# A two-layer block on one core: keys turned by DMA, the value product made transposed, the softmax division moved to the last addition, and TensorE's order changed, in the attention stage

## The chip, the cores and the metric

The kernel runs on one core of one Trainium2 chip. The metric is the device time of one launch in microseconds (us), the median of the runs. Engines are named as in the profile: PE is TensorE, PEld its weight loads, DVE is VectorE, ACT is ScalarE, POOL is GpSimd, SP is SyncE, which only issues DMAs.

## The reference

Input x is 32 sequences of 100 rows of 512 numbers, the context is 32 sequences of 361 rows of 512. Two layers follow. Layer 0 adds a summary of the context and then a mixture of 16 experts. Layer 1 adds an attention over the context and the own rows, and then a gated network with block-quantized weights. Only the attention is touched by the change:

```python
q = jnp.einsum('bsd,ed->bse', x, wq)
k_new = jnp.einsum('bsd,ed->bse', x, wk)
v_new = jnp.einsum('bsd,ed->bse', x, wv)
k = jnp.concatenate([k_cache, k_new], axis=1)
v = jnp.concatenate([v_cache, v_new], axis=1)
scores = jnp.einsum('bqd,bkd->bqk', q, k) * scale
attn = jax.nn.softmax(scores, axis=-1)
out = jnp.einsum('bqk,bkd->bqd', attn, v)
return jnp.einsum('bqd,ed->bqe', out, wo)
```

Here x is layer-normalized, both caches are the context, and the caller does x + tanh(g_xattn[1]) * result.

## The kernel before

One core does everything in five stages, one behind the other: summary, routing, experts, attention, quantized network. Each stage is a block of five instruction streams (one an engine) written by hand and tied by semaphores; the stages do not overlap. Matrices are split in two bf16 halves, a high one and the rest (HI, LO), and each product is made of three bf16 products (PAIRS). ScalarE copies a result out of PSUM as the high half, VectorE (for the context's values GpSimd) subtracts it to get the low half.

The attention stage handles one of 32 batches (sequences) at a time, in eight groups of four (NB = 4, GR = 8). `repeat` runs a body `part` once for a group. In a group the projections to q and to the new keys are made for four batches at once (`project`, 96 matmuls of 400 columns), at the end of the group before. Per batch TensorE makes the scores (`KT` and `nkT` against `qT`), the new values (`new_values`), the turned context keys (`turn_keys`, 12 f32 transposes into two PSUM banks that ScalarE and VectorE empty into `KT`), the turned probabilities (into `pT`), the value product (12 matmuls, weights `pT`, moving `V` or `Vn`), the turned attended rows (`turn_attended`, from `o` into `oT`) and the output projection (`output`, in two halves).

VectorE prepares the rows of batch b + 5 at the end of its part for batch b (`norm`): it adds two gathered expert rows (`fetched`, gathered by GpSimd in `fetch`) to `xin`, takes mean and variance, and norms them with a factor from GpSimd. SP stores the merged rows (x2), loads the next ones into the same buffer when the store is complete, loads the residual rows back, and stores the result (x3). ScalarE's queue loads the context into `arow` (variable `crow`), divides by the softmax sum while it copies the value product out (`o`), and makes the high halves of `V`.

What sets the order is thus the order in which each stream is written, and the waits in it. The lines of interest are 1488 and 1489 (low halves of V), 1502 (gather), 1538 and 1650 (key halves), 1633 to 1644 (merge, statistics, norm), 1696 (maximum), 1738 (row turns), 1748 (key turns), 1762 (projection), 1772 (new values), 1782 (turn of the attended rows), 1793 (output), 1820 (scores), 1846 (probabilities), 1864 (value product).

## Time and profile before

| | |
|---|---|
| median of 3 runs | 2319.0 us (2317.67 to 2322.78) |
| profiled execution | 2317.3 us, span 2315.6 us |
| mean granted TensorE clock | 0.951 of full speed |
| PE busy | 2058.2 us, 89% of the span |
| DVE busy | 1501.2 us, 65% |
| POOL busy | 796.2 us, 34% |
| ACT busy | 636.3 us, 27% |
| attention stage | about 873.6 to 1485.1 us of the span |

Busy times are sums over the whole program, in which the stages have different limits; a share of them says nothing about one stage. The stage's bounds are the first DMA issue of the attention stage and the first instruction of the stage behind it. In a timeline a matmul's busy time contains the drain of the last one, so that two neighbouring pieces overlap; what a piece costs TensorE is the distance from its start to the next start.

### The profile page before, as it was taken

The numbers are of one execution on the slowest core, as the hardware profiler recorded it, in microseconds if no ns is written. First come the engines' busy times: TensorE is split into PE (matmuls) and PEld (weight loads), VectorE is DVE, ScalarE is ACT, GpSimd is POOL, SyncE is SP. The second block draws the span as 40 slices with busy tenths as digits, with TensorE's granted clock in tenths as the row PEclk, the third lists the DMA queues.
The fourth block names the chain that finished last, engine by engine and source line by source line (L and its number), as shares of the span: only waits on it lengthen the run. The fifth ranks groups of instructions, "written<-read, shape, count | busy, mean of one in ns | idle before, by whom it ended". The sixth has DMA issues, their size and how long they took to land. (4 is left out here: it accounts for less than half of the span.)

```text
span 2315.6 us, 34846 instructions
## 1 busy us (share of the span) xinstructions
PE 2058.2 (89%) x11663; PEld 1139.5 (49%) x11663; DVE 1501.2 (65%) x2526; ACT 636.3 (27%) x1213; POOL 796.2 (34%) x598
## 2 busy tenths in 40 slices
PE   6872898899799993899999999599999999999998
PEld 1221545555477772566666666344444444444443
DVE  8967665763278873555555654267777777777774
ACT  1112122312166651444444443211111111111111
POOL 4544444342023332333334431133333333333332
PEclk9985899999899996999999999799999999999999
DMA  8736233112378764333334422123323323323322
GB/s 280 242 128 237 79 131 105 68 63 70 102 238 257 253 200 121 99 110 105 106 112 125 136 92 74 51 41 69 64 59 68 72 63 67 67 56 72 68 59 55
DMA packets 266029, 258.30 MB, mean 112 GB/s; under 512 B 152486, under 2 KB 177062, under 8 KB 265968
## 3 DMA queue, kind: packets, MB, share of 16 engines
q1 hardware_dynamic: 243280, 212.33, 31.7%
q10 hardware_dynamic: 12544, 23.66, 3.2%
q0 software_dynamic: 10144, 21.53, 3.0%
q8 instruction: 35, 0.57, 0.1%
q14 instruction: 26, 0.21, 0.0%
HBM read 166.68 MB, written 62.70 MB: 99 GB/s over the span
## 5 line engine op out<-in xcount | busy, mean ns | idle before, releaser
L2113 PE MATMUL bank<-gateT,xqT 128*128 128x512 bf16 x1200 | 279.8, 383 | 35.4 <-DMA xqT<-mxb 20.4
L2125 PE MATMUL bank<-downT,mhT 128*128 128x512 bf16 x1200 | 269.8, 382 | 6.6 <-DMA mhT<-hb 6.6
L2113 PE MATMUL bank<-upT,xqT 128*128 128x512 bf16 x1200 | 275.7, 379 | 0.0
L2113 PEld LDWEIGHTS bank<-gateT,xqT 128*128 128x128 bf16 x1200 | 116.3, 99 | 186.1 <-DVE hraw L2065 24.1
L1994 POOL TENSOR_TENSOR hq<-hr,hscale 128x1024 f32<-128x1024 f32 x50 | 95.5, 1911 | 288.2 <-DVE hr L2075 288.2
L2125 PEld LDWEIGHTS bank<-downT,mhT 128*128 128x128 bf16 x1200 | 118.0, 98 | 150.6 <-DMA mhT<-hb 7.1
L2113 PEld LDWEIGHTS bank<-upT,xqT 128*128 128x128 bf16 x1200 | 117.6, 98 | 142.2 <-issue 1.0
L2065 DVE TENSOR_TENSOR hraw<-mact,bank 128x512 f32<-128x512 f32 x100 | 68.3, 683 | 180.6 <-ACT mact L2028 180.6
L2024 ACT ACTIVATE hb<-hq 128x1024 bf16<-128x1024 f32 x50 | 52.8, 1057 | 439.4 <-POOL hq L1994 439.4
L1762 PE MATMUL bank<-xgT,wT 128*128 128x400 bf16 x768 | 132.7, 335 | 1.3 <-DVE xgT L1656 1.3
L1330 PE MATMUL bank<-xsT,gu 128*128 128x256 bf16 (+1 forms) x1152 | 130.5, 275 | 1.0 <-DVE xsT L1254 0.8
L1997 POOL TENSOR_TENSOR hb<-hq,hb 128x1024 bf16<-128x1024 f32 x50 | 106.6, 2133 | 61.0 <-ACT hb L2024 61.0
L1330 PEld LDWEIGHTS bank<-xsT,gu 128*128 128x128 bf16 (+1 forms) x1152 | 117.0, 107 | 17.0 <-issue 6.3
L942 PE MATMUL bank<-xT,gs 128*128 128x384 bf16 (+3 forms) x720 | 114.7, 312 | 9.8 <-DVE hs L770 8.8
L942 PE MATMUL bank<-xT,us 128*128 128x384 bf16 (+3 forms) x720 | 111.3, 306 | 0.0
L958 PE MATMUL bank<-ds_,hsT 128*128 128x512 bf16 (+1 forms) x450 | 105.4, 386 | 0.0
L396 PE MATMUL bank<-crow,wcol 128*4 128x512 f32 (+1 forms) x192 | 93.2, 638 | 11.5 <-DVE wcol L332 11.5
L1762 PEld LDWEIGHTS bank<-xgT,wT 128*128 128x128 bf16 x768 | 75.5, 98 | 56.2 <-issue 1.6
L458 POOL TENSOR_SCALAR arstd<-amv 100x1 f32<-100x1 f32 x32 | 7.4, 230 | 271.1 <-DVE amv L1639 271.1
L700 ACT ACTIVATE sg<-bank 128x384 f32<-128x384 f32 (+3 forms) x60 | 26.1, 436 | 268.6 <-PE bank L942 268.6
L1793 PE MATMUL bank<-wT,oT 128*100 128x512 bf16 x384 | 96.2, 388 | 3.6 <-ACT oT L1568 3.6
L1488 POOL TENSOR_TENSOR V<-arow,V 128x1024 bf16<-128x1024 f32 x32 | 68.9, 2152 | 84.4 <-ACT V L1562 83.6
(259 smaller groups left out, 3795.0 us busy)
## 6 DMA issues: line engine op xcount, KB each, us to landing
crow<-in_ctx SPq DMA_DIRECT2D x32, 512.0 KB, 5.4
arow<-in_ctx ACTq DMA_DIRECT2D x32, 512.0 KB, 3.9
gu_raw<-in_L_ffn_w_gate SPq DMA_DIRECT2D x16, 704.0 KB
gu_raw<-in_L_ffn_w_up SPq DMA_DIRECT2D x16, 704.0 KB
slots_d<-zeros SPq DMA_DIRECT2D x4, 2048.0 KB, 13.6
xs<-slots_d SPq DMA_DIRECT2D x16, 512.0 KB
down_raw<-in_L_ffn_w_down SPq DMA_DIRECT2D x16, 512.0 KB
eout_d<-eo SPq DMA_DIRECT2D x32, 256.0 KB, 2.1
```

Source lines behind the costliest of these rows:

```text
L396: ins = pe.matmul(bank[0][0:4, :], wcol[0:rows, r, m, :], crow[m][0:rows, r, :], start=m == 0 and r == 0, stop=m == 3 and r == 2)
L942: ins = pe.matmul(bank[2 * (q % 2) + v][0:rows_, 0:tn * P].rearrange("r (t q) -> r t q", q=P), w_[:, w, c, i0:i0 + rows_], xT[:, t0:t0 + t ...
L958: ins = pe.matmul(bank[4 + j % 3][:, :], hT[0:rows_, a, c, j * P:(j + 1) * P], ds_[0:rows_, w, c, :], start=n == 0, stop=n == 17)
L1330: ins = pe.matmul(bank[(k + m) % 2][0:rows, u * CAP:(u + 1) * CAP], gu[k][:, w, u, c, i0:i0 + rows], xsT[k][:, a, c, :], start=n == 0, sto ...
L1488: pool.tensor_tensor(V[:, LO, 0:2, :], crow[k][:, 0:2, :], V[:, HI, 0:2, :], ALU.subtract)
L1762: ins = pe.matmul(bank[(3, 5)[q % 2]][:, 0:NB * S], wT[:, h, c, w, (q % DC) * P:(q % DC + 1) * P], xgT[:, a, c, :], start=n == 0, stop=n = ...
L1793: ins = pe.matmul(bank[7][0:S, :], oT[:, a, c, :], wT[:, h, c, WO, :], start=c == 0 and n == 0, stop=c == DC - 1 and n == 2, skip_group_ch ...
L1994: pool.tensor_tensor(blocks(hq[j][:, :]), blocks(hr[:, :]), wide(hscale[:, :], MXB), ALU.mult).then_inc(hdq_done, 1)
L1997: pool.tensor_tensor(hb[j][:, LO, :], hq[j][:, :], hb[j][:, HI, :], ALU.subtract).then_inc(hq_lo, 1)
L2065: dve.tensor_tensor(hraw[:, v * D:(v + 1) * D], act_g[v][:, :], bank[2 + v][:, :], ALU.mult).then_inc(h_done, 1)
L2113: ins = pe.matmul(bank[2 * u + v][:, :], xqT[k][:, a, c, :], w[:, h, c, i0:i0 + D], start=n == 0, stop=n == 11)
L2125: ins = pe.matmul(bank[6 + k][:, :].rearrange("p (r q) -> p r q", r=4), hT[j][:, a, c, :], downT[:, h, 2 * j + c // 4:16:4, c % 4, :], sta ...
```

## The change

The change rewrites the attention stage.

1. The keys are no longer turned by TensorE. SP issues three transposing DMAs a batch that read the bf16 halves of `V` and write `KT`, which is padded to 368 columns and still single. `V` is doubled and its layout changed; its halves are made in three pieces.
2. The value product is made transposed: weights are 128 columns of `V` or `Vn`, moving is `pT`, 48 matmuls of 100 columns. Its result is `oT` at once; `o` and its turn are gone.
3. The division by the softmax sum moves from ScalarE's copy into the last addition, through `grinv`, the reciprocal times the gain.
4. The order on TensorE becomes: value product of batch b - 1, scores of b, output of b - 1, one batch of row turns, probabilities of b, new values of b + 1. On VectorE the merge and statistics of batch b + 5 (`gathered`) now stand between the maximum and the probabilities. The row buffers `xin`, `xn` and `pick` go from four to two, `xres` from two to one, `xgT` from one to two. The context loads move from ScalarE's queue to SP's. Bodies are unrolled by two.

```diff
-        V = sb("V", [P, 2, 3, D], BF16)
+        V = [sb(f"V{k}", [P, 3, 2, D], BF16) for k in range(2)]
-        KT = sb("KT", [P, 2, DC, CTX], BF16)
-        xin = [sb(f"xin{k}", [S, D]) for k in range(NB)]
-        pick = [sb(f"apick{k}", [S, 4], U32) for k in range(NB)]
+        KT = sb("KT", [P, 2, DC, KPAD], BF16)
+        xin = [sb(f"xin{k}", [S, D]) for k in range(2)]
+        pick = [sb(f"apick{k}", [S, 4], U32) for k in range(2)]
...
+                def turn_keys(b, k):
+                    if beyond(b, 1):
+                        sp.wait_ge(s_ps, b)
+                        apart(sp)
+                    for r, (t0, rows) in enumerate(KR):
+                        sp.wait_ge(v_lo, b * 3 + r + 1)
+                        apart(sp)
+                        sp.dma_start_transpose(
+                            KT[:, :, :, t0:t0 + rows].rearrange("p h c s -> p (h c) s"),
+                            V[k][0:rows, r, :, :].rearrange("p h d -> p (h d)")).then_inc(kT_in, 16)
...
+                for n in range(AHEAD):
+                    send_x2(n, n % 2)
+                    next_xin(n, n % 2)
+                    if n == 1:
+                        turn_keys(0, 0)
+                        load_ctx(2, 0)
...
+                        if not (last_of(t, GR) and i == NB - 1):
+                            turn_keys(b + 1, 1 - k)
+                        if inside(b + 3, B):
+                            load_ctx(b + 3, 1 - k)
+                        if beyond(b, 1):
+                            sp.wait_ge(x3_done, b)
+                            apart(sp)
+                            sp.dma_start(x3_d[bass.ds(b * S - S, S), :], xres[:, :]).then_inc(x3_out, 16)
+                        if normed(t, i):
+                            send_x2(b + AHEAD, 1 - k)
+                        if beyond(b, 1):
+                            sp.wait_ge(x3_out, b * 16)
+                            apart(sp)
+                            sp.wait_ge(x2_out[k], dma_count(b, k))
+                            apart(sp)
+                            sp.dma_start(xres[:, :], x2_d[bass.ds(b * S, S), :]).then_inc(xres_in, 16)
+                        if normed(t, i, 2):
+                            next_xin(b + AHEAD, 1 - k)
...
+                fetch(0, 0)
+                fetch(1, 1)
+                for n in range(AHEAD):
                     norm(n)
-                fetch(1, 0)
-                values(0, 0)
-                norm(NB)
-                fetch(1, 1)
+                    if n + 2 < AHEAD + 1:
+                        fetch(n + 2, n % 2)
+                    if n == 1:
+                        values(0, 0)
...
+                        if not (last_of(t, GR) and i == NB - 1):
+                            if beyond(b, 1):
+                                act.wait_ge(oT_ps, b)
+                                act.wait_ge(kT_in, b * 48)
+                            values_hi(b + 1, 1 - k)
...
+                def inverse(b, k):
+                    dve.wait_ge(exp_done, b + 1)
+                    dve.reciprocal(rinv[:, k:k + 1], esum[:, k:k + 1]).then_inc(rinv_done, 1)
+                    dve.wait_ge(rinv_done, b + 1)
+                    st.did(dve.tensor_scalar(grinv[:, k:k + 1], rinv[:, k:k + 1], gains[0:S, 1:2], None, ALU.mult))
...
+                def attend(b, k):
+                    pe.wait_ge(pT_hi, b + 1)
+                    pe.wait_ge(pT_lo, b + 1)
+                    pe.wait_ge(v_lo, b * 3 + 3)
+                    pe.wait_ge(vn_lo, b + 1)
                     if beyond(b, 1):
                         pe.wait_ge(oT_lo, b)
                     for c in range(DC):
+                        n = 0
+                        for r, (_, rows) in enumerate(VC):
+                            for a, h in ((HI, HI), (LO, HI), (HI, LO)):
+                                cols = slice(c * P, (c + 1) * P)
+                                keys = Vn[k][:, h, cols] if r == 3 else V[k][0:rows, r, h, cols]
+                                ins = pe.matmul(bank[1][:, c * S:(c + 1) * S], keys, pT[0:rows, a, r, :],
+                                                start=n == 0, stop=n == 11)
+                                n += 1
                     ins.then_inc(oT_ps, 1)
```

TensorE, before, from the probabilities of one batch to the key turns behind the next scores; `bank` is a PSUM bank, `arow` the context, the shape is that of the result:

```order
L1846 MATMUL bank<-ident,prob 128x100 x2
L1846 MATMUL bank<-ident,prob 105x100 x2
L1793 MATMUL bank<-wT,oT 100x512 x6
L1864 MATMUL bank<-V,pT 100x512 x9
L1864 MATMUL bank<-Vn,pT 100x512 x3
L1820 MATMUL bank<-KT,qT 100x361 x12
L1820 MATMUL bank<-nkT,qT 100x100 x12
L1738 MATMUL bank<-ident,axn 128x100 x8
L1782 MATMUL bank<-ident,o 128x100 x4
L1772 MATMUL bank<-wT,xgT 100x512 x12
L1748 MATMUL bank<-ident,arow 128x128 x2
L1748 MATMUL bank<-ident,arow 128x105
```

TensorE, after, from the last quarter of one value product to the first quarter of the next (each quarter is a pair of rows such as the first two):

```order
L1782 MATMUL bank<-pT,V 128x100 x9
L1782 MATMUL bank<-pT,Vn 128x100 x3
L1796 MATMUL bank<-KT,qT 100x361 x12
L1796 MATMUL bank<-nkT,qT 100x100 x12
L1809 MATMUL bank<-wT,oT 100x512 x12
L1738 MATMUL bank<-ident,axn 128x100 x4
L1820 MATMUL bank<-ident,prob 128x100 x2
L1820 MATMUL bank<-ident,prob 105x100 x2
L1764 MATMUL bank<-wT,xgT 100x512 x12
```

The key turns and the turn of the attended rows are gone, the output is in one piece, and the value product stands right ahead of the next scores.

VectorE, before, one batch from its maximum on:

```order
L1696 TENSOR_REDUCE anmax<-bank 100x1
L1699 TENSOR_SCALAR anmax<-anmax 100x1
L1656 TENSOR_TENSOR xgT<-bank,xgT 128x4x100 x2
L1674 TENSOR_TENSOR oT<-bank,oT 128x400
L1669 TENSOR_TENSOR Vn<-bank,Vn 100x512
L1650 TENSOR_TENSOR KT<-bank,KT 128x361 x4
L1713 RECIPROCAL arinv<-aesum 100x1
L1715 TENSOR_TENSOR pT<-bank,pT 128x200
L1717 TENSOR_TENSOR pT<-bank,pT 105x200
L1680 SCALAR_TENSOR_TENSOR xres<-bank,gains,xres 100x512
L1633 SCALAR_TENSOR_TENSOR xin<-fetched,apick,xin 100x512 x2
L1637 BN_STATS astats<-xin 100x6
```

VectorE, after, the same stretch:

```order
L1702 TENSOR_REDUCE anmax<-bank 100x1
L1705 TENSOR_SCALAR anmax<-anmax 100x1
L1632 SCALAR_TENSOR_TENSOR xin<-fetched,apick,xin 100x512 x2
L1636 BN_STATS astats<-xin 100x6
L1638 BN_AGGR amv<-astats 100x2
L1681 SCALAR_TENSOR_TENSOR xres<-bank,grinv,xres 100x512
L1673 RECIPROCAL arinv<-aesum 100x1
L1675 TENSOR_SCALAR grinv<-arinv,gains 100x1
L1650 TENSOR_TENSOR xgT<-bank,xgT 128x4x100
L1715 TENSOR_TENSOR pT<-bank,pT 128x200
L1717 TENSOR_TENSOR pT<-bank,pT 105x200
L1645 TENSOR_SCALAR axn<-xin,amv,arstd 100x512
```

The merge of the rows, its statistics and the addition now stand ahead of the two probability halves; the key halves are gone.

SP, before, one batch of stores and loads:

```order
L1447 DMA x_d<-xin 100x512
L1437 DMA xin<-xs_d 100x512
L1438 DMA apick<-pick_d 100x4
L1466 DMA x_d<-xres 100x512
L1441 DMA xres<-x_d 100x512
```

SP, after, one batch:

```order
L1461 DMA_TRANSPOSE KT<-V 128x8x128 x2
L1461 DMA_TRANSPOSE KT<-V 128x8x112
L1450 DMA arow<-in_ctx 128x2x512
L1452 DMA arow<-in_ctx 105x512
L1487 DMA x_d<-xres 100x512
L1440 DMA x_d<-xin 100x512
L1495 DMA xres<-x_d 100x512
L1434 DMA xin<-xs_d 100x512
L1435 DMA apick<-pick_d 100x4
```

Three transposes and two context loads have come onto SP's queue, ahead of the stores and loads of each batch.

## Rows read from the trace of the kernel before

**Rows 1.** Windows: stretch, length, busy (instructions) of each engine, clock, DMA share, GB/s

```profile
1091.31:1104.05 12.74, 12.61 (x82) 8.37 (x81) 8.11 (x18) 5.96 (x13) 6.37 (x6) 1.00 0.53 163
...
1078.57:1147.32 68.75, 68.06 (x434) 44.31 (x433) 38.91 (x81) 29.44 (x64) 25.60 (x24) 1.00 0.38 114
```

**Rows 2.** Timeline of TensorE, one batch: start, busy us, engine, line, operation

```profile
1019.96 2.12 PE L1864 MATMUL bank<-V,pT 128*100 128x512 bf16 x9
...
1022.56 2.02 PE L1820 MATMUL bank<-KT,qT 128*100 128x361 bf16 x12
1024.41 0.72 PE L1820 MATMUL bank<-nkT,qT 128*100 128x100 bf16 x12
1024.97 0.53 PE L1782 MATMUL bank<-ident,o 100*128 100x100 f32 x4
1025.33 2.75 PE L1772 MATMUL bank<-wT,xgT 128*100 128x512 bf16 x12
1027.93 0.79 PE L1748 MATMUL bank<-ident,arow 128*128 128x128 f32 x6
...
1030.75 0.52 PE L1846 MATMUL bank<-ident,prob 100*128 100x100 f32 x4
1031.11 1.46 PE L1793 MATMUL bank<-wT,oT 128*100 128x512 bf16 x6
1032.70 2.12 PE L1864 MATMUL bank<-V,pT 128*100 128x512 bf16 x9
```

**Rows 3.** Timeline of TensorE: a projection and what follows it

```profile
1057.60 16.40 PE L1762 MATMUL bank<-xgT,wT 128*128 128x400 bf16 x96
1073.84 0.52 PE L1846 MATMUL bank<-ident,prob 100*128 100x100 f32 x4
```

**Rows 4.** Groups by line in the attention stage: busy us, mean ns of one

```profile
L1633 DVE SCALAR_TENSOR_TENSOR xin<-fetched,apick,xin 100x512 f32<-100x512 f32 x58 | 43.3, 747 | 17.3 <-DMA fetched<-eout_d,apick 16.3
...
L1489 POOL TENSOR_TENSOR V<-arow,V 105x512 bf16<-105x512 f32 x32 | 37.1, 1159 | 0.0
...
L1637 DVE BATCH_NORM_STATS2 astats<-xin 100x6 f32<-100x512 f32 x32 | 22.2, 695 | 1.1
...
L1717 DVE TENSOR_TENSOR pT<-bank,pT 105x200 bf16<-105x200 f32 x32 | 11.3, 354 | 0.0
```

**Rows 5.** Timeline of one batch: maximum on VectorE, read-out of the sum on ScalarE

```profile
1093.91 0.64 DVE L1696 TENSOR_REDUCE anmax<-bank 100x1 f32<-100x461 f32 x1 [0.27 <-PE bank L1820]
...
1095.32 0.19 ACT L1585 ACTIVATION_READ_ACCUMULATOR prob<-bank,anmax 100x1 f32 x1
```

**Rows 6.** Line 1502, the gather: duration in ns and landing in us, min/median/max

```profile
L1502 POOL DMA_INDIRECT fetched<-eout_d,apick x58: 1069/1118/1346, 877.7 to 1382.5; - x58
...
DMA to landing us min/median/max: 3.7/4.4/9.5
```

**Rows 7.** Transposing DMAs of 128x1024 bf16, last stage: issue in ns, landing

```profile
L1935 SPq DMA_TRANSPOSE mhT<-hb x50: 1231/1232/1243, 1529.2 to 2297.9; - x50
...
DMA to landing us min/median/max: 3.0/3.1/4.1
```

**Rows 8.** SP's own waits: us in total, times, longest

```profile
SPq L1437 <- DMA x_d<-xin: 84.4, 28, 4.5
```

**Rows 9.** Timeline of the stage's start: first merge, first, second and fifth scores

```profile
888.81 1.54 DVE L1633 SCALAR_TENSOR_TENSOR xin<-fetched,apick,xin 100x512 f32<-100x512 f32 x2 [16.30 <-DMA fetched<-eout_d,apick]
...
932.79 2.01 PE L1820 MATMUL bank<-KT,qT 128*100 128x361 bf16 x12
...
953.57 2.14 PE L1820 MATMUL bank<-KT,qT 128*100 128x361 bf16 x12
...
1009.82 2.01 PE L1820 MATMUL bank<-KT,qT 128*100 128x361 bf16 x12
```

**Rows 10.** Page, DMA share in 40 slices of the span, tenths

```profile
DMA  8736233112378764333334422123323323323322
```

**Rows 11.** Window with two transposing DMAs (columns as in the first group)

```profile
1560.40:1565.80 5.40, 5.40 (x27) 2.45 (x25) 4.67 (x7) 0.42 (x1) 2.13 (x1) 1.00 0.53 99
```

493 lines of the change are left out of this document (208 added, 285 removed).

## The prediction

> **What bounds the kernel now.** I read the windows of one group of four batches first. In a group of 68.75 us TensorE is busy for 68.06 at full clock [rows 1]. The order of TensorE's own work [rows 2, 3] then shows that this is no artefact of modelled ends: each piece starts where the one before it runs out, and a batch without a projection repeats after 12.74 us. So in the attention stage only what shortens TensorE's row of work, or puts a wait into it, moves the end. The other stages are untouched. The rest of the profile matters for what comes next: the DMA share is 0.53 in a batch without projection and 0.38 over the group [rows 1], VectorE is busy for 8.11 of 12.74 us.
>
> **The TensorE ledger of a batch, from start to start** [rows 2]. Value product 2.60 (1019.96 to 1022.56); scores 1.85 + 0.56 = 2.41; turning the attended rows 0.36; new values 2.60 (12 matmuls of 512 columns, 0.217 each); output projection also 12 such, so 2.60, of which each half is 1.30. From 1027.93 to 1030.75 stand the 12 key transposes and one half: 2.82 - 1.30 = 1.52 for the keys with their waits. Turning the probabilities 0.36; then the second half and a wait on the copies of pT: the next batch begins at 1032.70, so 1.59 - 1.30 = 0.29. Eight row turns come in two of four batches: as the other turns, 0.09 each, 0.36 a batch over the group. The projection is 16.24, once a group [rows 3].
>
> **Removed.** Keys 1.52, attended turn 0.36, the last wait 0.29: 2.17 a batch. The eight key halves leave ScalarE and VectorE, where they hold nobody up beyond those waits.
>
> **The value product, transposed.** 12 matmuls of 512 columns become 48 of 100 columns, each with its own load of 128 weight columns. The nearest row is the score against new keys: bf16, 100 moving columns, a load of 100 columns each, 12 in 0.56 us, 0.0467 each [rows 2]. 48 x 0.0467 = 2.24 us, which is 0.36 less than now. From below: 512 columns in 0.217 give 0.042 per 100, 2.03 us. From above: a transpose of 100 f32 columns, 0.09 [rows 2], 4.32 us. I take 2.24, since type and size are those of the nearest row. "TensorE: Matmul & The Clock Gate" of the Trainium skill (Back-to-back issue gap) speaks against this: it gives about 81 ns for each load-and-matmul pair of 128 columns in a stream, which would make the product 3.9 us; this trace's 46.7 ns for 100 columns disagrees.
>
> So TensorE's bare batch is 2.24 + 2.41 + 2.60 + 0.36 + 0.36 + 2.60 = 10.57 us, and 26.8 with a projection.
>
> **What can now be late.** I walk one batch from S, the end of its score, when the maximum can start.
> VectorE, in its new order: maximum and scaling 0.87 (0.64 of it [rows 5], then as far as the scaling); the merge and statistics of batch b+5, now ahead of the probabilities: 2 x 0.747 + 0.695 + about 0.3 of aggregation and waits = 2.5; the addition, of the merge's form, 0.75; reciprocal and gain about 0.4; a row half about 0.6; two pT halves of 0.354, overlapping, 0.6 [rows 4]. With the gaps between them pT is ready at S + 5.9. ScalarE has the exponential ready some 1.6 after S (max starts 1093.91, exponential and read-out end at 1095.5 [rows 5]), before the turn at S + 2.8. TensorE would be at the product at S + 5.8 (2.60 + 0.36 + 0.36 + 2.60, less the overlap at its start). So VectorE's chain ends there last, by 0.1 to 0.2: product and next score add 4.65, the drain and the semaphore 0.2, period about 10.8. Any late input of the merge is a direct stall. Its gather is issued by GpSimd near S + 6.4 of the batch before and lands 4.4 later, 3.7 at best and 9.5 at worst [rows 6]: just in time.
> Keys: a transposing DMA costs SP 1.23 us to issue and lands 3.1 after [rows 7]. ScalarE makes the three high halves of V before S; GpSimd follows with 1.159 each [rows 4], starting about S - 1.1, so done at S + 2.4. Three issues end near S + 3.8, and the keys are in at S + 6 to 7; TensorE wants them at S + 8.2. Behind the transposes on SP stand the context load, two stores, the residual and the next row load. SP waits for the store of batch b+5 (sent at S + 6.6) before that load: 84.4 us in 28 waits, 3.0 each, at most 4.5 [rows 8]. It is free at S + 10.7 to 12.2, up to 1.4 later than the next score ends, which still leaves the keys about in time.
> DMA work: the two transposes in 5.4 us at share 0.53 took 1.43 each of all engines [rows 11]; three (368 of 384 rows) make 4.1. With 0.53 x 12.74 = 6.7 of today, or 0.38 x 17.2 = 6.5 on average, a batch holds 10.6 us of DMA work and lasts 10.8. That is nearly full; the batch with a projection drains it. "Advanced Engine Details and Errata" of the Trainium skill (X-Bar Transpose (TRN2)) says that such transposes go as fast as plain DMAs; at this group's rate (114 GB/s at 0.38) that would be 2.5 us, and the batch would hold 9.1. The trace here shows the slower rate.
> For late gathers and keys I allow 0.4 us: **period 11.2**, with 26.9 for one with a projection. From below 10.6, if all is in time; from above 13.0, the first rival below.
>
> **The start of the stage gets longer.** Today all four row loads and gathers go out at once; first merge 888.81, first score 932.79, second 953.57, fifth 1009.82 [rows 9]. Now there are two row buffers, and GpSimd issues gather n+2 ahead of the norm of n+1. So each further row costs: store to next load 3.3, load and landing about 3, two gather issues 2 x 1.12 + 0.3 [rows 6], norm 1.4: 10 us. The first row is normed near 892 (merge, statistics and norm behind a merge at 888.8 or a little sooner); three more 922; V of batch 0 on GpSimd, its transposes and a context load on SP in between add 5, the merge of batch 4 ahead of the last row half 4: projection at about 931. Its evictions on VectorE stand behind the norm of batch 4, 5 us more. Score 0 near 953, 20 later. But batch 0 now takes 11 to 12 (table load included) where it took 20.8, since today its keys and V wait there. Score 1 comes at about 965: **+12**, between +6 and +17.
>
> **Sum.** Between the second score and the last group stand 20 intervals without projection (2, then 6 x 3) and 7 with: today 56.25 (953.57 to 1009.82) + 6 x 68.75 = 468.75. After: 20 x 11.2 + 7 x 26.9 = 412.3, so -56.4. Last group, no rows to prepare: 3 x (12.74 - 10.2) = -7.6. Tail, without eviction and turn of the attended rows: -2. Start +12. Total -54.0. Against the profiled execution's 2317.3 that is 2263; the median of the three runs is 1.7 higher: **2265 us**.
>
> **Rivals.**
> *The DMA engines bind.* For: 10.6 us of work in 10.8, and no slice of the whole profile holds a share above 0.8 [rows 10]. At 0.8 a batch lasts 13: 20 x 1.8 = +36 on the sum, 2301. Against: a single microsecond can be at 1, and the projection gives slack. Chance 0.17, with milder forms from 2285 on.
> *The product is dearer*, because loads of 128 columns do not hide behind 100 moving ones. At 0.09 per pair +2.08 x 32 = 67, 2332; break-even at 0.082. Against: the 0.0467 row. By the rule of the Trainium skill named above the pair would stand about at that break-even. Chance 0.08, a third of it slower.
> *Keys too late, slower than before.* If three transposes on one queue do not overlap but land one after the other, beginning about a microsecond after S: at the median 3.1 they are in at S + 10.3, a period of 12.9 and 2299; the period at which nothing is gained is 13.9, reached at 3.4 each; at 4.1, the longest landing [rows 7], it is 15.9 and 2359. For: three in a row behind other loads, never seen so here, and a single KT buffer. Against: SP's issues are 1.23 and landings 3.1, so two in flight overlap. Chance 0.10.
> *Everything in time*: 20 x 10.6 and +6, under 2247. Chance 0.03.
>
> **The numbers.** The forecast, 2247 to 2285, has 0.62. Range 2247 to 2308 leaves out about 0.2. A measurement here tells 0.2%, some 5 us, from no change: faster 0.85, same 0.02, slower 0.13.
>
> **What would show it.** Product: 48 matmuls from start to start in 2.2 us, not 3.9. Period 10.8 to 11.5; the idle time ahead of it released by pT, that ahead of the score by KT. First projection near 931, score 0 near 953. DMA share 0.65 to 0.7 over a group. Transposes landing in 3 to 5 us. I am wrong if a wait on KT of over 3 us stands in every batch, if the gather holds VectorE's maximum-to-pT chain by 2 us or more, or if the start costs over 25.

## The result and the profile after

The changed kernel takes 2298.4 us (median, 2294.88 to 2300.01), the kernel before 2318.4 beside it: ratio 0.9913, 95% interval 0.9897 to 0.9929. It is faster by 20 us where 54 were forecast, inside the range (2247 to 2308) and far from the number. The profiled execution took 2294.9 us, its span is 2293.2. Its page answers to the table of before and to [rows 10]:

```profile
PE 1986.6 (87%) x12303; PEld 1114.5 (49%) x12303; DVE 1458.3 (64%) x2430; ACT 572.5 (25%) x1085; POOL 801.6 (35%) x632
...
DMA  9746242212177773466776665223332332223322
```

TensorE has 72 us less work, and only 22 us of that reached the end of the profile. The timeline of TensorE over one batch (start, busy, engine, line, operation; in brackets idle time ahead and what ended it), beside [rows 2]:

```profile
1158.68 0.56 PE L1782 MATMUL bank<-pT,V 128*128 128x100 bf16 x9 [1.14 <-DVE pT L1717]
...
1160.83 2.01 PE L1796 MATMUL bank<-KT,qT 128*100 128x361 bf16 x12
1162.67 0.72 PE L1796 MATMUL bank<-nkT,qT 128*100 128x100 bf16 x12
1163.23 2.76 PE L1809 MATMUL bank<-wT,oT 128*100 128x512 bf16 x12
1165.82 0.51 PE L1738 MATMUL bank<-ident,axn 100*128 100x100 f32 x4
1166.16 0.52 PE L1820 MATMUL bank<-ident,prob 100*128 100x100 f32 x4
1166.52 2.75 PE L1764 MATMUL bank<-wT,xgT 128*100 128x512 bf16 x12
1170.33 0.56 PE L1782 MATMUL bank<-pT,V 128*128 128x100 bf16 x9 [1.06 <-DVE pT L1717]
```

The 48 product matmuls take 2.15 us from start to start. All pieces add up to 10.5 us; the batch takes 11.65, and the difference is a wait on `pT`. Three batches in a row, then a whole group (columns as in [rows 1]):

```profile
1149.09:1160.83 11.74, 10.60 (x109) 7.83 (x106) 7.84 (x15) 4.36 (x10) 6.46 (x7) 1.00 0.62 144
1160.83:1172.48 11.65, 10.59 (x108) 7.83 (x106) 7.49 (x15) 4.35 (x10) 6.47 (x7) 1.00 0.80 186
1172.48:1187.05 14.57, 11.99 (x109) 9.22 (x106) 6.86 (x15) 4.35 (x10) 6.70 (x7) 0.88 0.89 206
...
1018.75:1085.62 66.87, 60.48 (x517) 41.84 (x515) 33.17 (x68) 21.44 (x48) 26.20 (x28) 0.97 0.67 164
```

The pattern repeats in four of the seven groups: two batches of 11.0 to 12.0, then a third of 13.4 to 14.9; in the other three the third is 11.3 to 11.8. Over the stretch of the forecast's sum (second score to the start of the last group) 20 intervals without a projection take 12.11 us in the mean, 7 with one 29.21, together 446.6 us; the forecast had 11.2, 26.9 and 412.3. That is 34 us too much. It is about the whole miss, which is 32 us between the profiled executions. 18 of the 34 lie in the 20 intervals and 16 in the 7. The waits from 966 to 1420 us, first the engines', then SP's own (us in total, times, longest):

```profile
DVE xin L1632 <- DMA fetched<-eout_d,apick: 27.0, 18, 3.5
PE bank L1782 <- DVE pT L1717: 16.1, 12, 2.6
...
POOL fetched L1531 <- DMA apick<-pick_d: 11.0, 7, 2.0
PE bank L1782 <- issue: 9.4, 9, 2.2
PE bank L1752 <- DVE xgT L1650: 6.0, 3, 3.5
...
PE bank L1796 <- DMA KT<-V: 2.7, 2, 1.9
```

```profile
SPq L54 <- DMA x_d<-xres: 124.7, 27, 6.9
...
SPq L54 <- DMA x_d<-xin: 16.4, 16, 3.2
```

Keys are nearly in time. Gathered rows are not, and SP stands 4.6 us a time at the store of the result (x3) that it has just sent, since the single residual buffer can't be loaded before. The "issue" row is waits ahead of the value product for which the profile names nothing. With all its rows together, those ahead of the projection too, TensorE stands 37.6 us in this stretch; in the kernel before it stood 2.5.

**Where the 34 us are.** Work, waits and the clock add up. For each kernel I take from the length of the stretch TensorE's waits and the time lost to a lower granted clock (the sum of 1 minus the clock over windows of 2 us, an estimate). What is left is the work, 396 to 402 us in the changed kernel and in every variant of it below. The forecast's bare row gives the same, 20 x 10.57 + 7 x 26.8 = 399 us, and the forecast allowed 13 on top. The changed kernel has 37.6 us of waits and about 10 us of lost clock. The lost clock is none in the kernel before, and the forecast had no term for it.

SP's timeline shows one round:

```profile
1164.99 4.23 SPq L1461 DMA_TRANSPOSE KT<-V  x3
1169.44 0.41 SPq L1450 DMA_DIRECT2D arow<-in_ctx  x1
1170.05 0.33 SPq L1452 DMA_DIRECT2D arow<-in_ctx  x1
1170.64 0.31 SPq L1487 DMA_DIRECT2D x_d<-xres  x1
1171.20 0.31 SPq L1440 DMA_DIRECT2D x_d<-xin  x1
1177.38 0.31 SPq L1495 DMA_DIRECT2D xres<-x_d  x1
...
1179.13 4.29 SPq L1461 DMA_TRANSPOSE KT<-V  x3
```

14.1 us from transposes to transposes, 6.2 of them between the store of x2 and the residual load. SP's own waits of the kernel before, in the same window from 966 to 1420 us:

```profile
SPq L1466 <- DVE xres L1680: 194.3, 22, 21.9
SPq L1441 <- DMA x_d<-xres: 74.6, 26, 3.6
SPq L1437 <- DMA x_d<-xin: 68.6, 22, 4.5
```

There SP stood at its two stores 143.2 us in all, as long as now (141.1). But it had 194.3 us of slack at VectorE's addition. Three transposes and two context loads, 5.6 us of issues a batch (1164.99 to 1170.64 above), and a shorter batch have used that slack up.

VectorE in the same batch, from its maximum to the probabilities:

```profile
1163.43 0.64 DVE L1702 TENSOR_REDUCE anmax<-bank 100x1 f32<-100x461 f32 x1 [1.29 <-PE bank L1796]
...
1164.69 2.17 DVE L1632 SCALAR_TENSOR_TENSOR xin<-fetched,apick,xin 100x512 f32<-100x512 f32 x2 [0.43 <-DMA fetched<-eout_d,apick]
1166.89 0.69 DVE L1636 BATCH_NORM_STATS2 astats<-xin 100x6 f32<-100x512 f32 x1
...
1167.88 0.75 DVE L1681 SCALAR_TENSOR_TENSOR xres<-bank,grinv,xres 100x512 f32<-100x512 f32 x1
...
1169.62 0.36 DVE L1717 TENSOR_TENSOR pT<-bank,pT 105x200 bf16<-105x200 f32 x1
```

`pT` is ready 6.55 us after S, the end of the score, not 5.9. The merge takes 2.17 us instead of 1.5 while GpSimd subtracts beside it, and it has waited 0.43 for its rows.

### The profile page after: what moved, and what is told of

The parts are those of the page before. It is cut to its first block and busy times, and to the rows that moved or that the text cites. A ratio compares the mean times of both kernels' runs of the same rounds, so it can differ in the third digit from the quotient of the medians.

```text
span 2293.2 us, 35908 instructions
## 1 busy us (share of the span) xinstructions
PE 1986.6 (87%) x12303; PEld 1114.5 (49%) x12303; DVE 1458.3 (64%) x2430; ACT 572.5 (25%) x1085; POOL 801.6 (35%) x632
## 5 line engine op out<-in xcount | busy, mean ns | idle before, releaser
L1520 POOL TENSOR_TENSOR V<-arow,V 128x512 bf16<-128x512 f32 (+1 forms) x96 | 109.6, 1168 | 197.0 <-ACT V L1576 197.0
L2000 ACT ACTIVATE hb<-hq 128x1024 bf16<-128x1024 f32 x50 | 52.8, 1057 | 439.8 <-POOL hq L1970 439.8
L1782 PE MATMUL bank<-pT,V 128*128 128x100 bf16 (+1 forms) x1152 | 72.2, 210 | 27.8 <-DVE pT L1717 16.1
L942 PEld LDWEIGHTS bank<-xT,gs 128*128 128x128 bf16 (+1 forms) x720 | 71.5, 103 | 48.2 <-issue 15.4
```

The lines of the kernel that those rows point to most:

```text
L942: ins = pe.matmul(bank[2 * (q % 2) + v][0:rows_, 0:tn * P].rearrange("r (t q) -> r t q", q=P), w_[:, w, c, i0:i0 + rows_], xT[:, t0:t0 + t ...
L1520: pool.tensor_tensor(V[k][0:rows, r, LO, :], crow[k][0:rows, r, :], V[k][0:rows, r, HI, :], ALU.subtract).then_inc(v_lo, 1)
```

## The experiments

Times are medians, the ratio is to the kernel before, run beside. "Spacing" is the mean of the 20 intervals without a projection / of the 7 with one (changed kernel: 12.11 / 29.21), read from the profiled execution. The letters A to H name the rival explanations; each is stated in the expectations, A and B in that of run 1, C in 5, D and E in 9, F in 13, G in 14, H in 17. "Lost clock" is the estimate above.

**1. Merge late.** VectorE's `gathered` goes behind the `pT` halves, and `norm` behind the low half of the new values.

```diff
-                        if normed(t, i):
-                            gathered(b + AHEAD, 1 - k)
...
                         if normed(t, i):
-                            norm(b + AHEAD, 1 - k)
+                            gathered(b + AHEAD, 1 - k)
                         if not (last_of(t, GR) and i == NB - 1):
                             new_values_lo(b + 1, 1 - k)
+                        if normed(t, i):
+                            norm(b + AHEAD, 1 - k)
```

> On VectorE the merge and statistics of batch b+5 move from between the maximum and the probability halves to behind those halves; everything else is as in the changed kernel. Theory A (VectorE's chain from maximum to pT is what TensorE waits for, because the merge in it is slow and its gather late): pT is ready before TensorE arrives, batches without a projection go from about 12.2 to 10.6 to 10.9 us, those with one from 29.2 to 27, and 20 x 1.4 + 7 x 2.2 = 43 us go: 2255, between 2250 and 2272. Theory B (the DMA engines are full, keys and gathers late whatever VectorE does): the idle time moves in front of the scores, released by KT, batches stay at 12 us or more, the time stays above 2285.

Measured 2295.1 us, 0.9906 (0.9889 to 0.9922); spacing 12.20 / 28.96. The batch behind a projection takes 10.43 us, TensorE's own pace, the next 12.1 to 14.1, the third 11.9 to 14.5. The time is B's, the mechanism is not: TensorE waited 3.0 us for keys. A new wait has come:

```profile
DVE xres L1681 <- DMA xres<-x_d: 85.4, 19, 5.6
```

**2. GpSimd's V low halves short** (8 of 512 columns; the low values are left out otherwise).

```diff
-    V[k][0:rows, r, LO, :]
+    V[k][0:rows, r, LO, 0:8]
```

> GpSimd makes the low halves of V for 8 of 512 columns only, from batch 2 on (the rest keeps old values, so that part of the computation is left out); all DMAs and waits stay. Theory A1 (the merge is slow because it runs beside GpSimd's three subtractions): the two merge instructions go from 2.2 to 2.5 us back to 1.53 for both, pT is ready 0.7 to 1.0 us sooner, the time falls by 15 to 25 us, to 2273 to 2284. Theory A2 (only the late gather counts) and B (DMA full): under 6 us fall, 2292 or more.

Measured 2300.9 us, 0.9926 (0.9910 to 0.9943); spacing 12.68 / 29.01. The merge is at 752 ns each again (937 in the mean in the changed kernel) as A1 said, and nothing is gained: the first batch is shorter (10.4 to 10.8), the third is 13.8 to 16.5.

**3. Small transposes** (16 rows by 128 columns, so keys are those of the first batches).

```diff
+    sp.dma_start_transpose(KT[:, 0, 0:1, t0:t0 + 16], V[k][0:16, r, 0, 0:P]).then_inc(kT_in, 16)
```

> From batch 2 on each transposing DMA moves 16 x 128 elements instead of 128 x 1024, so that part of the keys is left out; order, waits and counts stay. Some 4 us of DMA work a batch are gone. Theory B (DMA engines full): all stalls go, batches without projection at 10.6, the time about 2255. Theory A: gathers land after 4.4 instead of 6.2 us, which takes their wait out of VectorE's chain (27 us in 18 waits, most of it), but the merge still runs beside GpSimd: 2278 to 2288.

Measured 2279.2 us, 0.9837 (0.9821 to 0.9854); spacing 11.71 / 28.30: A's number. From 1000 to 1400 us the DMA share is 0.40 (0.67 in the changed kernel, 0.38 before), and still TensorE waits 31.9 us, SP 106.6 us at the stores of x3, and gathers land in 5.7 us. So the share by itself isn't what holds the kernel.

**4. No gathers in the loop** (the merge adds old rows).

```diff
-                                fetch(b + AHEAD + 1, k)
```

> The gathers behind the sixth are left out (the merge adds old rows), with their waits; the transposes and other DMAs stay. Theory A2 (a late gather holds VectorE's chain): its 27 us of waits go and with them 15 to 27 us of time, 2272 to 2284. Theory A1 (the merge beside GpSimd is the larger part): the merge, now always starting early, always overlaps the subtractions, at most 12 us fall, 2286 or more. Theory B: 400 KB of 2.7 MB of DMA work a batch are gone, some 5 us fall at most.

Measured 2267.6 us, 0.9787 (0.9771 to 0.9804); spacing 11.47 / 27.26.

This is below the range of every theory. It takes out the wait for gathered rows itself, together with their bytes, so it doesn't tell the two apart. In 3 and 4 the lost clock is under 2 us. A floor of 11.4 to 11.7 us stays. The next four ask whether it is SP's round or the bytes.

**5. Two residual buffers.** `xn` becomes single to make room.

```diff
-        xres = sb("xres", [S, D])
+        xres = [sb(f"xres{k}", [S, D]) for k in range(2)]
...
-                            sp.wait_ge(x3_out, b * 16)
+                                sp.wait_ge(x3_out[k], dma_count(b, k) - 16)
```

> Change beside the changed kernel: the residual rows get two buffers that take turns (room for the second comes from the normalised rows, which need one buffer only, since their turn always comes before the next are made). SyncE then no longer waits for the store of x3 that it has just sent before it loads the next residual; everything else is as in the changed kernel, every byte is still moved. Theory C (SyncE's one serial queue sets a cycle of 13 to 14 us for a batch, where TensorE's own is 10.6, and 31 waits for the x3 store, 4.4 us each, are its largest part): the cycle from one batch's first key transpose to the next's falls to 10.5 to 11.5 us, VectorE's wait for gathered rows (27.0 us over 18 times) falls under 10 us, and the time is 2270 to 2282 us, against 2298.4 of the changed kernel. Theory B (the DMA engines, 0.80 to 0.89 busy in these batches, can't deliver faster, whoever issues): the same waits come back at the stores of x2 and at the gathers, and the time stays within 0.3% of the changed kernel, 2292 to 2304 us.

Measured 2293.3 us, 0.9902 (0.9885 to 0.9918); spacing 12.09 / 28.81. Theory C, in this form, is refuted, and the number is B's. SP's wait at the store of x3 was replaced by one of the same size at the store of x2, 124.2 us over 25 times, and the wait for gathered rows grew to 32.6 us over 19 times.

**6. Context loads on ScalarE's queue.**

```diff
-                            load_ctx(b + 3, 1 - k)
+                            act.wait_ge(v_lo, b * 3 + 6)
+                            act.dma_start(crow[1 - k][:, 0:2, :], ...)
```

> Change beside the changed kernel: the two context loads of a batch are issued by ScalarE behind its last copy of the batch, and no longer by SyncE; the same bytes. SyncE's queue loses two issues, 1.2 us from the first of them to the x3 store (1156.15 to 1157.38). Theory C (SyncE's serial queue is the limit): its cycle of 13 to 14 us shortens by about 1.2 us, in some 20 batches outside the projections, so the time is 2275 to 2288 us. Theory B (the DMA engines are full): the same 2298 us within 0.3%, and the waits of SyncE for its stores grow by as much as the issues left free.

Measured 2326.0 us, 1.0043 (1.0020 to 1.0066), neither's number. The ten runs lie between 2313.4 and 2341.5, and the profile is of the shortest; its spacing is 13.00 / 29.55. SP's waits at its stores of x2 rose from 16.4 to 62.4 us and those of x3 fell from 124.7 to 81.0: 143.4 in all against 141.1. TensorE waited 16.2 us over 8 times for keys. A second queue took issues from SP and freed no time at the stores. The context now also goes out at another moment, behind ScalarE's last copy; why the kernel is this much slower is open.

**7. Both of these.** The edits of 5 and 6 together.

> Change beside the changed kernel: both of the two before, two residual buffers and the context loads on ScalarE's queue. Theory C: SyncE's cycle falls under TensorE's 10.6 us, batches without a projection take 10.6 to 11.3 us, and the time is 2255 to 2272 us. Theory B: batches stay at 12 us and more with the DMA engines at 0.8 to 0.9, and the time is 2290 to 2304 us. If the residual's wait is the whole of it, this kernel equals the one with two residual buffers alone within 4 us.

Measured 2323.2 us, 1.0047 (1.0024 to 1.0070), with runs from 2317.7 to 2335.1; slower than both ranges. Within that scatter it equals 6, so the second residual buffer mends nothing of it.

**8. Small context loads** (two of 32 KB, 64 instead of 722 KB a batch; the expectation's "600 KB" is off, the profile lists 512 and 210).

```diff
-                            load_ctx(b + 3, 1 - k)
+                            for c in range(2):
+                                sp.dma_start(crow[1 - k][0:16, c, :], row[0:16, :]).then_inc(crow_in[1 - k], 16)
```

> Change beside the changed kernel: from the fourth batch on each of the two context loads brings 16 rows (32 KB) instead of the whole context of a batch (600 KB in the two), so the values are those of an earlier batch; all issues, waits and conversions stay. It takes bytes from the DMA engines and nothing from SyncE's queue. The share of the context in a batch's DMA work is an estimate from the bytes: 600 KB of some 2.2 MB. Theory B (the DMA engines are the limit): the share in the batches falls from 0.80 to 0.89 to about 0.6, the waits go, and the time is 2262 to 2275 us. Theory C (the serial queue with waits for its own stores): the stores land somewhat sooner, perhaps by 1 us of 4.4 each, and the time is 2280 to 2292 us.

Measured 2271.4 us, 0.9801 (0.9784 to 0.9817); spacing 11.57 / 27.35, with 11.65 or 11.74 repeated to the hundredth. It is B's number. TensorE's waits fell from 37.6 to 23.0 us and the lost clock from 10 to none, together the 24 us by which the stretch is shorter. The window from 1000 to 1400 us of this run has a DMA share of 0.55, against 0.67 in the changed kernel:

```profile
1000.00:1400.00 400.00, 378.74 (x3279) 261.58 (x3278) 219.12 (x424) 136.80 (x306) 156.36 (x167) 1.00 0.55 126
```

The same stores, on the same queue, with the same waits written, now cost SP 51.2 us (x3) and 33.1 (x2), 84.3 where they cost 141.1. Beside experiment 3, which has the lower share (0.40) and 106.6 us at x3, this points to the bytes issued right ahead of a store, and not to the mean share, as what lengthens its landing.

**9. Merge late and small context.** The edits of 1 and 8 together.

> Change beside the changed kernel: VectorE's merge of gathered rows behind the probability halves (as in the run with the merge late) together with context loads of 32 KB (as in the run with the small context, so the values are those of an earlier batch). Theory D (two limits that take turns: VectorE's order, merge ahead of the probability halves, gives a floor of 11.7 us for a batch; the loop around the one buffer for gathered rows, merge, statistics, GpSimd's two issues, landing 6 to 8 us under DMA load, gives 12 to 14 us. Either alone hides the gain of removing the other): each of the two gave 2295 and 2271 us alone, together batches fall from 11.7 to 10.4 to 10.8 us, 22 of them, and the time is 2243 to 2256 us. Rival E (the merge's place is worth nothing, the floor of 11.7 us is something else): the time is that of the small context alone, 2267 to 2275 us.

Measured 2289.9 us, 0.9884 (0.9868 to 0.9901); spacing 12.06 / 29.12. Neither D's number nor E's: the late merge made the small context's kernel 18 us slower. VectorE waited 80.3 us over 19 times for the residual, and SP 57.2 us for the normalised rows. SP loads the residual behind the store of x2, that store waits for the norm, and the norm has moved behind the merge: this wait does not need the bytes.

**10. Gathers ahead of the inverse root** on GpSimd.

```diff
-                            norm(b + AHEAD)
                             if normed(t, i, 1):
                                 fetch(b + AHEAD + 1, k)
+                            norm(b + AHEAD)
```

VectorE halves the new values ahead of its `norm` as well.

> Change beside the changed kernel: GpSimd issues the two gathers for the next rows as soon as VectorE's merge has freed their buffer, and takes the inverse root behind them (before it stood ahead of them); VectorE halves the new values before it normalises. Every byte and every operation stays. In the changed kernel the merge ended at 1166.86 and the first gather was issued at 1169.36; without statistics and root between them it can go at about 1167.3, 2.0 us sooner. Theory D (the loop around the one buffer for gathered rows sets the slow batches): VectorE's wait for gathered rows (27.0 us over 18 times) falls under 8 us, batches of 14.6 us become 11.7 to 12.6, and the time is 2276 to 2287 us. Theory B (bytes in flight are the limit): the gathers, issued 2 us sooner, land 2 us later after issue, and the time stays at 2292 to 2304 us.

Measured 2318.0 us, 1.0002 (0.9991 to 1.0013); spacing 12.81 / 30.14. Worse than the changed kernel, and outside both ranges: GpSimd now stands at the picks (107.7 us over 18 times, at most 8.0) with the root queued behind, the norm waits for the root (63.5 us), SP's store for the norm (58.5 us), and the next picks for that store. Read from the order of the streams, waits of three engines close into a ring.

**11. Late merge, gathers first, residual early.** Two residual buffers, residual load ahead of the store of x2, and:

```diff
-                    sp.wait_ge(xn_done, n + 1)
+                    sp.wait_ge(x2_done, n + 1)
                     apart(sp)
                     sp.dma_start(x2_d[bass.ds(n * S, S), :], xin[k][:, :]).then_inc(x2_out[k], 16)
```

> A version with the whole computation, built on the changed kernel by order alone: VectorE merges behind the probability halves, GpSimd issues gathers ahead of the inverse root, one buffer of normalised rows and two of residual rows, SyncE loads the residual ahead of the store of x2, and that store waits for the merge and no longer for the normalisation. Theory D: the gather's loop is merge 1.5 us, issue 0.5 + 2.6 us, landing 6.2 us, so about 10.8 us, near TensorE's 10.45 us; batches 10.4 to 11.5 us, groups 58.5 to 61 us, time 2250 to 2268 us. Theory B (bytes): the three batches and the projection still take 65 us and the time is 2288 to 2300 us.

Measured 2346.0 us, 1.0126 (1.0109 to 1.0143), the slowest of all and outside both ranges. GpSimd waits for the merge (176.2 us) ahead of the root, VectorE stands at the norm (68.6 us), and its half of the attended rows, queued behind, comes late for TensorE's output: in one batch that half ends at 1183.50, and the output starts at 1183.60, after 3.45 us of standing.

**12. The kernel before with small context loads.** The edit of 8, on ScalarE's queue where that kernel has them.

> The kernel before, with the same cut of the context loads as in the run with the small context: 16 rows of 2 KB in each of the two loads from the third batch on, so the values are those of an earlier batch. It asks whether the kernel before was already held by transfers. Its batches of 12.74 us had a DMA share of 0.53. Theory D (the limit by transfers is new with the change, by the three transposing transfers and the shorter batch): 2311 to 2325 us, no change from 2318. Theory that the same limit held before: 2290 to 2305 us.

Measured 2318.3 us, 1.0003 (0.9994 to 1.0013). The same cut is worth nothing there and 27 us after the change: the limit is new, as D said.

The remaining six are orders of the same work. **13. Residual early**, as 11, but GpSimd in the changed kernel's order.

```diff
-                        if normed(t, i):
-                            send_x2(b + AHEAD, 1 - k)
...
                             sp.dma_start(xres[k][:, :], x2_d[bass.ds(b * S, S), :]).then_inc(xres_in[k], 16)
+                        if normed(t, i):
+                            send_x2(b + AHEAD, 1 - k)
```

> A version with the whole computation, by order alone: VectorE merges behind the probability halves (as in the run with the merge late), but now two residual buffers, the residual loaded ahead of the store of x2, and that store waits for the merge and not for the normalisation; GpSimd in the changed kernel's order. Theory F (with the merge late SyncE waits for the normalised rows, 58.2 us over 27 times, before it loads the residual that VectorE's addition needs ahead of the probability halves, 85.4 us over 19 times; that wait ate the 1.2 us a batch that the later merge gives): the wait for the residual goes, batches take 10.4 to 11.6 us, and the time is 2258 to 2280 us. Theory B (bytes): the transfers hold it at 2290 to 2300 us all the same, with the wait moved to the gathers.

Measured 2293.2 us, 0.9886 (0.9869 to 0.9902); spacing 12.29 / 29.60: B's number, though the wait did not go to the gathers (1.6 us). The stretch is 6 us longer than the changed kernel's, the start of the stage 5 us shorter (second score at 961.93, not 966.97), and the lost clock is 20 us, twice the changed kernel's. The residual's wait fell from 85.4 to 17.9 us; now SP waits for the store of x2, 136.7 us over 24 times, and TensorE for keys, 31.0 us over 13:

```profile
1174.38 0.31 SPq L1441 DMA_DIRECT2D x_d<-xin  x1
1181.59 0.29 SPq L1435 DMA_DIRECT2D xin<-xs_d  x1
1182.15 0.29 SPq L1436 DMA_DIRECT2D apick<-pick_d  x1
1182.68 4.09 SPq L1464 DMA_TRANSPOSE KT<-V  x3
```

**14. Context loads last** in SP's round of the changed kernel.

```diff
-                            load_ctx(b + 3, 1 - k)
...
                             next_xin(b + AHEAD, 1 - k)
+                            load_ctx(b + 3, 1 - k)
```

> The changed kernel with one edit: SyncE issues the two context loads of a batch last, behind the loads of x2's rows, and no longer between the key transposes and the store of x3; the same bytes and issues. In the changed kernel the context (722 KB, issued at 1169.44 and 1170.05) and the two gathers (1169.36 to 1171.95) went out together, and the gathered rows arrived 6.2 us behind the second issue. Theory G (the gathers and the small transfers of SyncE's loop lose to the context's burst beside them, so its place is what counts): landing of the gathers 4 to 5 us, VectorE's wait for them (27.0 us) under 10 us, SyncE's wait for the x3 store (124.7 us over 27 times) under 60 us, the time 2268 to 2284 us. Theory B (the sum of the bytes counts): the context's burst hits other transfers, the keys' transposes first, and the time is 2292 to 2306 us.

Measured 2306.9 us, 0.9956 (0.9942 to 0.9970); spacing 13.08 / 28.20. G is refuted and B's range missed by 1 us. The gathers' wait went (4.2 us; they land in 5.0), the x3 stores' fell to 66.6 us, both as G said, and the keys' came (31.3 us over 12): the context now goes out right ahead of the transposes. Here the place of the burst decided only whom it hits.

**15. Orders of 13 and 14 together; 16. two residual buffers with 14.**

> A version with the whole computation: the residual-early order with the late merge and the context loads last. Theories F and G together: batches at TensorE's own pace, 10.4 to 10.9 us, projections about 26.5 us, the time 2242 to 2262 us. If only F holds, as the run with the residual early; if only bytes count, 2290 to 2300 us.

> The run with two residual buffers (2293.3 us) with the context loads last in SyncE's order; merge in the changed kernel's place. Theory G: waits for gathered rows go, batches stand at the floor that the merge's place gives, 11.65 to 11.75 us, and the time is 2266 to 2278 us, like the small context's 2271. Theory B: 2288 to 2298 us.

Measured 2297.4 us, 0.9915 (0.9898 to 0.9931), and 2307.1, 0.9958 (0.9946 to 0.9971). Nothing is gained on 13 or 14: TensorE waits for keys 36.8 and 31.8 us. The first is "only bytes count", the second is slower than both its ranges.

**17. Wait deferred.** On top of 13, SP waits for the store of x2 one batch later.

```diff
                             turn_keys(b + 1, 1 - k)
+                        if beyond(b, 1) and normed(t, i, 1):
+                            next_xin(b - 1 + AHEAD, k)
...
-                        if normed(t, i, 2):
-                            next_xin(b + AHEAD, 1 - k)
```

> The run with the residual early with one move: SyncE's wait for the store of x2, and the loads of the next rows and picks behind it, stand behind the next batch's key transposes and no longer ahead of them. Whole computation, the same issues and bytes. In the run with the residual early SyncE stood 7.2 us at that wait (1174.38 to 1181.59) and its next key transposes went out at 1182.68; 24 such waits were 136.7 us, and TensorE waited 31.0 us over 13 times for keys. Theory H (it is a wait for a transfer just sent, anywhere in SyncE's one queue, that costs; the orders tried so far only moved it from one store to the other): the key transposes leave as soon as scores end, no completion is waited for that was not issued a batch earlier, batches 10.4 to 11.3 us, projections 27 to 28 us, the time 2252 to 2272 us. Theory B (the sum of the bytes): the landing times stretch instead, batches stay at 12 to 15 us and the time at 2288 to 2300 us.

Measured 2281.9 us, 0.9852 (0.9836 to 0.9869); spacing 11.80 / 29.50. From 2293.2 by one wait's place. The number lies between H's range and B's: SP's waits at stores no longer show among its waits, and the residual is late instead, 53.2 us over 16 times. It was issued at 1165.14:

```profile
1171.20 0.75 DVE L1686 SCALAR_TENSOR_TENSOR xres<-bank,grinv,xres 100x512 f32<-100x512 f32 x1 [4.12 <-DMA xres<-x_d]
```

**18. All such waits early.** On top of 17, the residual load stands ahead of the key transposes, and the picks, with a semaphore of their own, right behind the store of x2.

```diff
+                        if beyond(b, 1):
+                            if beyond(b, 2):
+                                sp.wait_ge(x3_out[k], dma_count(b, k) - 16)
+                            sp.dma_start(xres[k][:, :], x2_d[bass.ds(b * S, S), :]).then_inc(xres_in[k], 16)
                         if not (last_of(t, GR) and i == NB - 1):
                             turn_keys(b + 1, 1 - k)
...
                             send_x2(b + AHEAD, 1 - k)
+                        if normed(t, i, 2):
+                            load_pick(b + AHEAD + 2, 1 - k)
```

> The run with the wait deferred, whole computation, with two more moves on SyncE's queue: the residual load goes out ahead of the key transposes, into the time in which SyncE stood idle for the scores (in the run with the wait deferred it was issued at 1165.14 and its rows were there at 1171.2, 6 us later, while VectorE stood 4.12 us), and the picks get a count of their own and are loaded right behind the store of x2 (GpSimd waited for them 43.2 us over 19 times). The same issues and bytes. Theory H (waits for transfers just sent set the pace): VectorE's wait for the residual (53.2 us over 16 times) and GpSimd's for the picks go under 10 us each, batches 10.4 to 11.3 us, projections 27 to 28.5 us, the time 2252 to 2268 us. Theory B (the sum of the bytes): the waits move to keys and gathers, with the share of the DMA engines as it was, 0.72, or higher, and the time is 2276 to 2286 us, as that run.

Measured 2271.0 us, 0.9806 (0.9782 to 0.9829); spacing 11.57 / 28.38. It is the fastest kernel with the whole computation, 27 us faster than the changed one by the medians (25 between the profiled executions), with the same bytes. 7 of these come from the start of the stage (second score at 959.65, not 966.97). The number lies between the ranges, 3 us above H's and 5 below B's, and the spacing of 11.57 is above the 10.4 to 11.3 that H had. The waits for residual and picks are gone, as H said; the share in the window is 0.68, as good as the changed kernel's 0.67. TensorE waits 23.1 us, nearly all for keys, as long as in 8; the 7 us by which its stretch is longer than there are about the lost clock (9 us here, none in 8). Of SP's waits for a store one is left, ahead of the transposes:

```profile
1000.00:1400.00 400.00, 380.36 (x3285) 265.71 (x3284) 196.38 (x418) 135.45 (x303) 152.95 (x165) 0.98 0.68 167
```

```profile
PE bank L1808 <- DMA KT<-V: 20.5, 13, 3.7
...
DVE xin L1645 <- DMA fetched<-eout_d,apick: 5.4, 10, 0.9
```

```profile
SPq L54 <- DMA x_d<-xres: 110.8, 29, 6.2
```

Most of it lies where SP would wait for scores and values anyway, not all. In one batch SP gets past it at 1169.26 and sends the transposes at 1169.81; GpSimd had begun the three pieces of values at 1167.38, so the first was there near 1168.5 (a third of 3.38 us), and TensorE then waits 1.88 us:

```profile
1165.07 0.31 SPq L1439 DMA_DIRECT2D apick<-pick_d  x1
1169.26 0.32 SPq L1494 DMA_DIRECT2D xres<-x_d  x1
1169.81 4.68 SPq L1467 DMA_TRANSPOSE KT<-V  x3
```

```profile
1176.31 2.04 PE L1808 MATMUL bank<-KT,qT 128*100 128x361 bf16 x12 [1.88 <-DMA KT<-V]
```

## Why the prediction was right in sign and wrong in size

**Right.** TensorE's ledger: the product measured 2.15 us (2.24 forecast), the row of work 10.5 (10.57); the last group's batches 10.25 in the mean (10.2). The start: the second score stands at 966.97, +13.4 (+12 forecast); score 0 at 956.6 (953).

```profile
934.89 19.29 PE L1752 MATMUL bank<-xgT,wT 128*128 128x400 bf16 x96 [3.61 <-DVE xgT L1650]
...
956.61 2.00 PE L1796 MATMUL bank<-KT,qT 128*100 128x361 bf16 x12
966.97 2.01 PE L1796 MATMUL bank<-KT,qT 128*100 128x361 bf16 x12
```

DMA work: 10.6 us a batch forecast, 0.67 of 66.87 / 4 measured, 11.2. Keys in time: only 2.7 us of waits. The sign came out of this ledger; that the time still fell inside the range is owed to the room that the range gave to a rival at its upper end, and not to the walk of one batch.

**The step that failed** is "For late gathers and keys I allow 0.4 us: period 11.2, with 26.9 for one with a projection". Three things were in it: VectorE's chain, SP's round, and a granted clock taken as full. The 0.4 was an allowance without a price from any row. Measured: 12.11 and 29.21, with 37.6 us of waits and about 10 of lost clock where the forecast allowed 13 together.

*VectorE's chain* was put at S + 5.9 and is at S + 6.55, since the merge takes 2.17 us beside GpSimd (1.54 alone) and waits 0.43 for its rows. That makes the floor of 11.65 to 11.74 which stays with small context loads. Experiments 1, 13, 17 and 18, with the merge behind the probabilities, have 10.44 us in the first batch of each group, and experiment 2, with the merge in its place but fast, has 10.4 to 10.8. So the cause is the slowed merge in that place. But removing this limit alone gains nothing (1 and 2), because the next one stands right behind it.

*SP's round* was taken from the waits of before, "3.0 each, at most 4.5" [rows 8], and found free at S + 10.7 to 12.2. In the two rounds from 1151.87 and 1164.99 it is free at S + 13.0 and S + 15.5. The 3.0 is the wait at the store of x2 alone. The residual load waits for the store of x3 too, now with a single buffer; the walk left that wait out. The two together measured 141.1 us over 27 rounds, 5.2 each, and the one at x3 is 6.9 at most. Three transposes and 722 KB of context go out on the same queue just ahead of the stores. The round is 13 to 14 us where TensorE's is 10.5, and what it loses in three batches it regains only in the projection. I had noted that the DMA engines would be nearly full and priced that only as a share (0.8 binds), not as landing time in a queue that waits for what it has just sent: gathers land in 6.1 us at the median (4.4 before [rows 6]).

*The clock* had no term at all. It follows the waits, see below.

How much is order and how much bytes? With the bytes untouched, 13, 17 and 18 lead from 2293.2 to 2271.0 through moves on SP's queue and a count of their own for the picks; so about 22 us are order. In the stretch that is 36.6 to 23.1 us of waits and 20 to 9 of lost clock. With the order untouched, cutting the context's bytes gives 27 us. The two overlap and were not run together in one kernel, so no sum is claimed. Theory B had its number in 1, 2, 5, 8, 13 and 15. Its strong form, that full engines hold the time whoever waits where, is refuted by 17 and 18, and by 3, which has waits of 31.9 us at a share of 0.40. Theory C, that the x3 wait alone is the cause, is refuted by 5. What fits all runs is both in one: bytes issued right ahead lengthen a landing (3, 8 and 14), and a wait at a just-sent transfer in SP's one queue can turn that length into lost time. Not each such wait does: 18 still stands 110.8 us at stores of x3. What of 18's 28.4 us with a projection (26.9 forecast) is left is open; late keys behind SP's last such wait are part of it. No run came to the forecast's 2265.

A late input costs more than its wait. In the batch of 14.57 us TensorE had stood 2.58 us for `pT`; the granted clock of the window is 0.88, over the product alone 0.57, and the product took 3.54 us (1183.51 to 1187.05) where it takes 2.15:

```profile
1183.51 0.91 PE L1782 MATMUL bank<-pT,V 128*128 128x100 bf16 x9 [2.58 <-DVE pT L1717]
1184.22 0.45 PE L1782 MATMUL bank<-pT,Vn 100*128 100x100 bf16 x3
...
1187.05 2.01 PE L1796 MATMUL bank<-KT,qT 128*100 128x361 bf16 x12
```

The changed kernel has four such stretches, near 1057, 1184, 1252 and 1331 us, each at the lower of the two levels (0.5 of full speed, 1.2 instead of 2.4 GHz) in its middle, each behind one or two waits of TensorE of 1.9 to 3.5 us. In experiment 8, whose longest wait of TensorE is 1.6 us, there is none; in 3 a wait of 2.7 us brought none either, so which wait is enough is not shown. By the estimate above they cost about 10 us of the 34, and about 20 in 13 and 17 in 6.

**Rivals.** "The DMA engines bind" (0.17, milder forms from 2285 on) was nearest, though its mechanism, a ceiling at a share of 0.8, is not what was seen. Even before, the first slice of [rows 10] reads 8, which is 0.8 to 0.9; its window has 0.84. 18 runs at 0.73 from 1150 to 1300 us, faster, where the changed kernel has 0.67, and single batches reach 0.89. "The product is dearer" is refuted by 2.15 us. "Keys too late" did not come in the changed kernel (2.7 us), and came in 6 and in 13 to 18 (14.6 to 36.8 us) where the transposes went out later or right behind the context.

## What to carry to other kernels

When a change shortens the bounding engine's round, price the round of the DMA-issuing queue as an engine of its own: every issue, and every wait for a transfer sent in the same round, at the landing time under the new load. Put such waits a round later, or into time in which the queue idles anyway. Where two limits stand close together, one taken away alone may show little: the late merge was worth 3 us alone. Taking two away can meet a third, as in 9, so look after each step for who waits now. And price the clock: add up work, waits and lost clock over the same stretch before naming a cause.

## What the runs showed of the hardware

- Issuing a transposing DMA of 16 rows by 128 columns took SP nearly as long as a whole one: 1.10 us at the median (experiment 3), a whole one 1.25 (changed kernel).
- SP's wait at the 200 KB store of x3 was 124.7 / 27 = 4.6 us in the mean with 722 KB issued just ahead, and 51.2 / 28 = 1.8 us with 64 KB ahead (experiment 8). With the transposes small and the 722 KB left (experiment 3), it was 106.6 / 29 = 3.7. The Trainium skill, "DMA: Bandwidth & Descriptors" (Queues, rings and completion order), says that a transfer's completion is counted only after all earlier writes of the same DMA engine, across its queues. The traces fit this rule without proving it: experiment 6, with the same bytes on a second queue, left the waits at both stores at 143.4 us in all, against 141.1.
- Two scalar-tensor-tensor operations took 1.54 us alone and 2.17 beside GpSimd's subtractions (changed kernel); with those cut to 8 columns (experiment 2) each took 752 ns in the mean, against 937.
- The granted clock of the stretch was 1.00 in the kernel before, in 3 and in 8, and fell to 0.5 in four places of the changed kernel, each behind waits of TensorE of 1.9 to 3.5 us. The product that follows one of them took 3.54 us instead of 2.15.
